# The product of edge rows and one-hots in four instructions in place of one, in a stage that sums edges into nodes

**Trace summary.** One profiled execution on the slowest core, in us unless ns is written; L12 is line 12 of the kernel. 1 busy time (PEld: TensorE's weight loads), 2 busy tenths in 40 slices (PEclk: granted clock), 3 DMA queues, 4 the chain that ended last, 5 costly groups with the idle time before them and its releaser, 6 DMA issues. The chain is left out here.

```text
span 11007.4 us, 242155 instructions
## 1 busy us (share of the span) xinstructions
PE 7979.6 (72%) x60118; PEld 5819.1 (53%) x60119; DVE 7733.9 (70%) x25514; ACT 4813.2 (44%) x16219; POOL 7321.4 (67%) x12018
## 2 busy tenths in 40 slices
PE   3222222379996888866677686888888888888887
PEld 1000000057775665644444443777777777777776
DVE  6333333468887666635555487889999899999987
ACT  0000000047774445422222102777767766776775
POOL 2777777777775777726777201777777777777775
PEclk9656555589998999968999897999999999999998
DMA  5111111023332333313333492000000000000000
GB/s 150 29 29 29 29 29 27 20 64 77 78 77 67 73 73 74 73 33 91 89 90 90 96 199 57 21 21 21 21 21 21 21 21 21 21 21 21 21 22 22
DMA packets 828471, 567.96 MB, mean 52 GB/s; under 512 B 588110, under 2 KB 763941, under 8 KB 825674
## 3 DMA queue, kind: packets, MB, share of 16 engines
q0 software_dynamic: 218720, 330.70, 11.1%
q1 hardware_dynamic: 596842, 196.50, 9.8%
q10 hardware_dynamic: 12480, 35.51, 0.9%
HBM read 482.70 MB, written 79.57 MB: 51 GB/s over the span
## 5 line engine op out<-in xcount | busy, mean ns | idle before, releaser
L2440 POOL DMA_INDIRECT l_source_rows<-node_table,l_edge_rows x866 | 854.3, 986 | 948.8 <-DMA l_edge_rows<-rows_by_dst 689.3
L585 PE MATMUL rank<-onehots,upper_h 128*128 128x427 f16 x812 | 368.4, 454 | 1387.3 <-DVE pos L536 1381.0
L535 DVE CUSTOM_DVE_ANT_0 junk<-rank,onehots 128x401 f16<-128x401 f32 x812 | 458.3, 564 | 1166.0 <-POOLq L609 1165.6
L1327 POOL DMA_INDIRECT l1s_tile_rows<-node_table,l1s_tile_rows x864 | 989.0, 1145 | 353.4 <-issue 258.0
L1709 POOL DMA_INDIRECT l2s_node_rows<-node_table,l2s_edge_rows x864 | 869.3, 1006 | 499.2 <-issue 262.7
L605 POOL DMA_INDIRECT rows_by_src<-row_s,pos_i x812 | 782.7, 964 | 431.5 <-issue 427.9
L585 PEld LDWEIGHTS rank<-onehots,upper_h 128*128 128x128 f16 x812 | 81.2, 100 | 1865.2 <-DVE pos L536 1864.2
L908 POOL DMA_INDIRECT l_source_rows<-node_table,l_edge_rows x880 | 871.3, 990 | 279.0 <-issue 206.6
L605 POOL DMA_INDIRECT rows_by_dst<-row_d,pos_i x812 | 784.1, 966 | 267.4 <-issue 267.4
L1722 ACT ACTIVATE l2s_rows_by_edge<-l2s_node_rows,l2s_edge_rows 128x160 f32<-128x160 f32 x864 | 299.2, 417 | 865.8 <-DMA l2s_node_rows<-node_table,l2s_edge_rows 865.8
L1453 ACT COPY l1s_pair_rows<-l1s_tile_rows 128x200 f32 x1240 | 352.4, 355 | 603.4 <-POOLq L1332 583.8
(11 more groups left out here) (580 smaller groups left out, 27093.6 us busy)
## 6 DMA issues: line engine op xcount, KB each, us to landing
l_xv_by<-h_turned_l SPq DMA_DIRECT2D x120, 320.0 KB
l_source_rows<-node_table,l_edge_rows POOLq DMA_INDIRECT x1746
l_xs_by<-h_turned_l SPq DMA_DIRECT2D x40, 640.0 KB
rows_by_src<-pad_rows_s ACTq DMA_DIRECT2D x16, 1053.0 KB
l1s_tile_rows<-rows_by_src SPq DMA_DIRECT2D x216, 78.0 KB
l2s_edge_rows<-rows_by_src SPq DMA_DIRECT2D x216, 78.0 KB
l_edge_rows<-rows_by_dst SPq DMA_DIRECT2D x220, 72.0 KB, 2.0
l_edge_rows<-rows_by_dst SPq DMA_DIRECT2D x433, 36.0 KB
```

The costliest lines, as they stand in the source:

```text
L535: nc.vector.tensor_tensor_reduce(junk[:, t % SETS, RS], rank[:, 1, t % STREAMS, RS], hots[:, t, RS], 1.0, 0.0, ALU.mult, ALU.add, pos[:, k ...
L1327: pool.indirect_dma_start(ring[:, t, 0:XW], None, table, bass.IndirectOffsetOnAxis(ap=ring[:, t, XW + S_DST:XW + S_DST + 1].bitcast(U32), ...
L2440: pool.indirect_dma_start(xg[u][:, s, :], None, K["table0"], bass.IndirectOffsetOnAxis(ap=pay[u][:, s, D_SRC:D_SRC + 1].bitcast(U32), axis ...
```

**Starting point.**

- median of 3 runs: 11017.17 us (11013.29 to 11042.03)
- the profiled execution's own time: 11009.26 us
- its span: 11007.4 us
- granted TensorE clock, mean of the span: 0.884
- first product of the stage starts: 3538.7 us
- last product of the stage starts: 4815.4 us
- busy from 3560 to 4800 us (1240 us): TensorE: 1005.08 us
- VectorE: 742.16 us
- ScalarE: 602.32 us
- GpSimd: 959.49 us

**Task.**

```python
def fctp_messages(x, e, W1, W2, W3, W4):
    xs, xv = _split(x, MUL0_N, MUL1_N)      # 64 scalars, 32 vectors
    es, ev = _split(e, MUL0_E, MUL1_E)      # 8 scalars, 8 vectors
    s1 = jnp.einsum('ea,eb,abc->ec', xs, es, W1) * ...
    s2 = jnp.einsum('eai,ebi,abc->ec', xv, ev, W2) * ...
    v1 = jnp.einsum('ea,ebi,abc->eci', xs, ev, W3) * ...
    v2 = jnp.einsum('eai,eb,abc->eci', xv, es, W4) * ...
    ...
tp = fctp_messages(node_features[col], edge_attr_tensor, W1, W2, W3, W4)
messages = tp @ Wm + bm
agg = jax.ops.segment_sum(messages, row, num_segments=N_NODES)
```

**Patch.** The product L1360 is issued as four instructions of 128 x 256, one per slot, in place of one of 128 x 1024. Inputs, output and arithmetic are the same; the semaphore is raised by the last of the four.

```diff
                     dve.wait_ge(hot_done, it * QB + (q + 1))
-                    nc.vector.tensor_tensor(eh[r][:, :, 0:channels, :],
-                                            free(pay[q][:, 0, edge_col:edge_col + 1], [RW, QUAD], [1, channels], [0, G]),
-                                            free(hot, [CH * G, QUAD], [0, channels], [1, G]), ALU.mult).then_inc(built, 1)
+                    for s in range(QUAD):
+                        ins = nc.vector.tensor_tensor(eh[r][:, s, 0:channels, :], free(pay[q][:, s, edge_col:edge_col + 1], [1, channels], [0, G]),
+                                                      free(eh[r][:, s, channels, :], [0, channels], [1, G]), ALU.mult)
+                    ins.then_inc(built, 1)
```

**Estimate beforehand.** The prediction took GpSimd's 864 back-to-back gathers to bound the node-sum stage; stretching falling from 172 to some 40 us gains about 130 us, less about 25 us for thin margin, giving 10,910 us, range 10,875 to 10,985.

**After the run.** New time over old: 0.9886, so faster.

| | before | after |
|---|---|---|
| median | 11017.17 us (11011.49 to 11042.03, 5 runs) | 10895.27 us (10892.36 to 10906.95, 5 runs) |
| span of the profiled execution | 11007.4 us | 10890.5 us |
| granted TensorE clock, mean | 0.884 | 0.887 |
| stage, first to last product start | 3538.7 to 4815.4: 1276.7 us | 3539.9 to 4694.1: 1154.2 us |

The ratio after / before is 0.9886, 95% interval 0.9874 to 0.9897. The span fell by 116.9 us and this stage by 122.5 us; the rest of the kernel came out 5.6 us longer, too little to be told from the spread of the runs. All five runs of the changed kernel are faster than all five of the kernel before.

What follows compares the result with a forecast made beforehand.

Steps and rivals of the forecast that it cites:

- GpSimd never stops and sets the stage: Second layer's node-sum stage, about 1,280 us: GpSimd issues 864 gathers without stopping, 1.45 us each, against 1.25 us undisturbed.
- The stretched gathers are the product's doing: Node-sum stage: gathers starting inside VectorE's product are stretched, one by 0.45 us; stretched gathers make up 172 us.
- The hold passes at the end of each instruction, even with the next right behind: Between VectorE and GpSimd: a gather is held only until the running instruction ends, so holds are at most 0.42 us.
- the sign of the forecast: Whole kernel: faster by over 0.3% at chance 0.87, within 0.3% at 0.08, slower by over 0.3% at 0.05.
- The named way to a slower kernel: Node-sum stage: four products keep one hold of 1.4 us, time near 11,045 us; slower by over 0.3% had chance 0.05.
- Some 40 us of stretching would be left of 172: GpSimd's gathers: about a third are hit, at 0.1 to 0.15 us each, leaving some 40 us stretched in place of 172.
- 0.20 us more of VectorE a group, to 1.35 us, hidden because VectorE's 304 rounds are only 1,005 us: VectorE's product: 0.20 us more per group, 304 times, 61 us, mostly hidden as its rounds stay under GpSimd's pace.
- 25 us off for the thin margin: Node-sum stage: about 25 us taken off the gain for GpSimd's thin margin over VectorE and TensorE rounds with batch ends.
- the 130: Node-sum stage: gain of about 130 us from less stretching of gathers, before the deduction for the thin margin.

**Why the prediction was right.**

It said 10,910 us, with 10,875 to 10,985; 10,895.27 was measured. The main cause of the gain: in this stage GpSimd's 864 gathers set the pace, and a gather that starts while VectorE runs an instruction with two SBUF inputs takes longer by what is left of that instruction, less 0.13 us. A product of 1024 columns held gathers for up to 1.0 us; four of 256 hold for 0.25 us at most, since the gather passes between them. The mean gather fell from 1.148 to 0.997 us, the stage from 1276.7 to 1154.2 us.

- **GpSimd never stops and sets the stage.** Shown: without the gathers the old kernel ran 165 us faster, and before the change ScalarE waited 543 us for gathers to land, after it 76 us.
- **The stretched gathers are the product's doing.** Shown: with the product as long as before (1.22 us) but its one-hots read from PSUM, the longest gather was 977 ns in place of 1980, and the ratio to the old kernel 0.9876.
- **The hold passes at the end of each instruction, even with the next right behind.** Shown for the change: the longest gather was 1980 ns with one instruction of 1024 columns, 1452 with two of 512, 1199 with four of 256, and in the changed kernel 247 of 260 gathers with another product right behind were held for the running one alone, 12 not at all and one for 0.02 us more. It isn't a rule for pieces of every size: with eight of 128 columns, 37 of 864 gathers were held through the next piece as well, and the longest took 1287 ns. The step came from one gather in the first layer, and it was the one on which the sign of the forecast hung; that it held at 256 columns was more than this one gather could promise. The named way to a slower kernel, that four products keep one hold of 1.4 us, didn't occur.
- **Some 40 us of stretching would be left of 172.** (0.997 less 0.948) x 864 is 42 us, and 305 of 864 gathers started inside a product, where a third was forecast. How many are hit, and how late in a product, depends on how the two engines' rounds fall: with two products of 512 columns, whose longest hold is twice as long, the mean gather was shorter still, 0.977 us. This part of the forecast was in part luck.
- **0.20 us more of VectorE a group, to 1.35 us, hidden because VectorE's 304 rounds are only 1,005 us.** The 1.35 us is exact, and it is mostly hidden: with gathers left out, four products were 17 us slower than one, of a possible 61 us. The 1,005 us is not what the other engines need: with the gathers left out the stage still took 1,131 us, as much as the 1,127 us from the changed kernel's first gather to its last.
- **25 us off for the thin margin.** The term that was mis-sized. The stage gained 122.5 us of the 130, so the loss was about 8 us, 4 of them more idle time between gathers. That there is little margin was right: the changed stage is 23 us above what it takes with no gathers at all. Two products of 512 columns, or one from PSUM, came out 15 us lower in the median on the same chip (10,885 against 10,900 us) with overlapping intervals; eight of 128 ran 52 us longer in the stage than four, because VectorE's round grew to 3.52 us and GpSimd began to wait for free ring entries.

What stays open: which of TensorE and VectorE now sets the pace of a group. TensorE's busy share (88% against 73%) and ScalarE's 376 us of waiting for its results point to TensorE; no run here changed TensorE's work.

**What to carry to other kernels.**

Where GpSimd issues indirect DMAs back to back and sets the pace, compare the minimum and the maximum of their duration. If the long ones start inside a VectorE instruction with two SBUF inputs and are longer by what is left of it, either cut that instruction into a few pieces or bring one input from PSUM; both gave 1.1 to 1.3% here. Stop cutting when VectorE's own round (0.06 to 0.08 us more for each further piece) comes near the next limit: two and four pieces were as good as each other, eight gave back a third of the gain. These limits are this kernel's; on another they have to be measured.

**What the runs showed of the hardware.**

- A hold costs a gather its overlap with the holding instruction less about 0.13 us: 0.45 us of 0.58, and 0.24 of 0.38 in the changed kernel; 283 of 289 gathers of the kernel before fit. A product that begins after the gather has started costs it nothing: none of the 564 gathers of the kernel before that started outside a product is more than 0.01 us over.
- The hold can run on into the next instruction: 35 of 132 gathers did so that started in the last 0.13 us of a 128-column product with another behind it. None of 55 did between products of 512 columns and none of 12 between products of 256.
- The hold is hardly felt by VectorE: the product took 1224 to 1298 ns beside the gathers and 1224 to 1228 without them.
- Reading the one-hots from PSUM costs VectorE nothing: 1.220 us for 1024 columns against 1.225, and 0.415 for 256 against 0.418.
- A scalar operand in SBUF beside one SBUF input doesn't hold either: with the combined instruction (0..7 in PSUM, the node in SBUF as scalar, the attribute in SBUF) the longest gather was 963 ns.
